# A transformer and Mamba block on one core: GpSimd's products by halves, fewer steps on VectorE, a new placement

## The chip, the core and the metric

The kernel runs on one core of a Trainium2 chip. The time is that of one launch in microseconds (us) on the device. The engines are PE (TensorE: matrix products, writes to PSUM), DVE (VectorE), ACT (ScalarE), POOL (GpSimd, which can't reach PSUM) and SP (SyncE, which here only issues DMAs). Each has its own queue of instructions that run in order; they wait for each other by semaphores. SBUF is the working memory of 128 partitions, PSUM holds the matrix products in eight banks of 512 f32 columns.

## What is computed

x has 32 images (batch entries) of 512 tokens and 256 features. It goes through a layer norm, attention (16 heads of 16, 4 heads of keys and values, causal), a gated feed-forward of 688, three Mamba layers, a residual sum, and a layer of 8 experts picked by the largest logit, with a second residual sum:

```python
x = x + attn_block(layernorm(x))          # attention, ffn, then 3 mamba layers
x = x + moe(layernorm(x))

def mamba_block(x, ...):
    xn = rmsnorm(x, nw); xz = xn @ win
    xb, z = xz[..., :D], xz[..., D:]
    xc = silu(dwconv(xb, cw, cb))         # 4 taps over time
    y = ssm(xc, ...)                      # h = a * h + b * x, per feature and state
    return x + y * silu(z) @ wout

def step(h, inp):                         # 512 steps, h is [256 features, 16 states]
    a, bb, xt, ct = inp
    h = a * h + bb * xt[..., None]
    y = jnp.sum(h * ct[:, None, :], axis=-1) + dskip * xt

logits = xt @ Wg.T; top1 = argmax(logits) # on the layer-normed x
y = y + (top1 == e) * (gelu((xhat * s + b) @ w1 + b1) @ w2 + b2)   # for each expert e
```

## The kernel before, in words

Features lie on the partitions in two halves (HF = 2) of 128, tokens along the columns (T = 512). The recurrence of a Mamba layer is cut into 16 units (NS). Each unit holds 32 features with 4 states on the partitions, twice, so it is a tile `state` of 128 x 2 x 512, one of a ring of NR = 5. A unit has these steps, with the name of its column in `UNITS`:

- `b`, `c` (SP): the rows of B and C are read from memory, each read serves two units (`brow`, `crow`, two buffers each).
- `drive` (POOL, line 1431): state = `urep` x `brow`, one product of 128 x 1024. For 4 of the 16 units (`OWN`) DVE makes it instead (line 1217, semaphore `u_made`).
- `decay` (ACT, line 975): exp of the step width times A into `dk`, one PSUM bank per half; a half may be written once the scan of the unit before has read it.
- `scan` (DVE, line 1224): the recurrence over time, by halves of 512 columns, in place.
- `weigh` (POOL, line 1419): state = state x `crow`, one product of 128 x 1024, after both scans.
- `sum` (PE, line 704): for every two units, a matrix product that adds the four states into `yb`. Only then is a place of the ring free for a new `drive`.

Around them stand the steps of a layer. CHAIN ends one: `gated` (DVE, y times silu(z)), `out` (PE, by half), `added` (DVE, to the residual `resid`). BEGIN starts the next one of another image: `square`, `root`, `stat`, `norm`, the projections `xb` and `z`, the convolution `conv`, `silus`, `rows`, `dl`, `soft`, `step` and `drive` (the step width and its product with the input, `mA`), which SP writes out (`put`) and reads back spread over the partitions (`spread`). All of these share one PSUM bank, `mb`. EXPERT holds the steps of the experts for one image and HEAD those of norm, attention and feed-forward for another; both share the three banks `hb`.

The order is written out by hand. Time is cut in half-units; a turn has 3 phases of 32 of them (TURN = 96), and in one turn each of three layers, on different images, runs its 16 units, while one image goes through HEAD and one through EXPERT. `CHAIN`, `BEGIN`, `DURING`, `EXPERT` and the lists `PLACE` say for every step and engine in which half-unit its instructions stand, and `UNITS` by how many half-units a unit's step runs ahead of (negative) or behind its slot. `run` walks the half-units and calls each engine's functions. The numbers order each engine's own queue only; across engines the semaphores decide.

The parts that the change touches:

- `x_x1` (line 1274): x0, the block's first input, is read back by SP (`x_x0`, line 636) into `hxn`, and DVE adds it to `resid`. `x_mean` then starts the experts' layer norm.
- `x_pick` (lines 1287 to 1292): the logits are copied from PSUM to the tile `lg` in SBUF, and five small operations of DVE find the first of the largest.
- `h_max` on PE and DVE (lines 851, 853, 1346): the maxima of q k for each of 16 heads and each of 4 blocks of 128 rows. `MAXB` puts the four blocks of one head, of 128, 384, 512 and 256 columns, in the three banks; each block takes a product, a mask (a product with `identb`) and a reduction on DVE.
- The loads: some 45 DMAs of weights, all issued by SP; x of the first image comes after them, when the first block of the program is over.

## Time and profile before

| | us |
|---|---|
| three runs, median (lowest to highest) | 9265.67 (9263.96 to 9268.0) |
| the profiled execution's own time | 9251.23 |
| its span, first to last instruction | 9249.4 |
| busy in the span: PE, DVE | 7103.7 (77%), 7346.7 (79%) |
| busy in the span: ACT, POOL | 5325.0 (58%), 6488.7 (70%) |
| mean granted clock of PE, share of full speed | 0.885 |
| chain that ended last: PE, DVE, ACT | 31%, 29%, 16% |
| chain: issue, DMA, POOL | 11%, 7%, 4% |

The profile is of one execution. Busy time is the time in which an engine works on an instruction. The chain is followed back from the last instruction to what released each one; its shares say through which engines the time ran. Here it changes engine all the time, so the shares name no single bound. The work repeats image after image, so one period in the middle of the span says most.

### The profile page before, as it was taken

To read this page: it belongs to the slowest core of one execution; us is meant where nothing else is said; L and a number is where in the kernel's file an instruction comes from. 1 tells how busy PE (TensorE), PEld (TensorE's weight loads), DVE (VectorE), ACT (ScalarE), POOL (GpSimd) and SP (SyncE) were. 2 spreads that over 40 slices of the span, in tenths; PEclk is the share of its full clock that TensorE was granted. 3 is DMA by queue.
4 is the path that set the end of the run, shared out by engine and by line. 5 is a ranking of instruction groups with operands and counts; after the bars stand their busy time and mean duration, and the time that the engine had idled before them with its cause. 6 is when DMAs were issued, how large, how long until landed. Compare 5 with 4: busy or idle time off the path is not lost.

```text
span 9249.4 us, 92985 instructions
## 1 busy us (share of the span) xinstructions
PE 7103.7 (77%) x30224; PEld 2700.4 (29%) x30224; DVE 7346.7 (79%) x8478; ACT 5325.0 (58%) x8387; POOL 6488.7 (70%) x2701
## 2 busy tenths in 40 slices
PE   5677788777778777788777788777788877788754
PEld 2223333223323222333322333322333322333311
DVE  2588888888888878888878888888888888888874
ACT  2455566565566565566565566565566565566542
POOL 0377777767777767777767777766777766777784
PEclk8888899988899888899888899888899988899976
DMA  2244443434443434343444343444443444443331
GB/s 52 74 115 123 118 121 110 128 105 119 118 122 114 122 111 120 113 129 110 117 114 120 111 132 106 117 115 119 117 126 107 118 114 118 119 124 109 114 119 52
DMA packets 668759, 1044.26 MB, mean 113 GB/s; under 512 B 93800, under 2 KB 240976, under 8 KB 668240
## 3 DMA queue, kind: packets, MB, share of 16 engines
q1 hardware_dynamic: 668272, 1038.31, 38.5%
q8 instruction: 239, 3.92, 0.2%
q14 instruction: 248, 2.03, 0.1%
HBM read 859.25 MB, written 178.78 MB: 112 GB/s over the span
## 4 chain that ended last, share of the span: by engine, by line
PE 31%; DVE 29%; ACT 16%; issue 11%; DMA 7%; POOL 4%; SPq 2%; DVEq 0%; POOLq 0%; ACTq 0%
DVE state L1224 9%; PE mb L682 9%; PE hb L682 8%; DVE parts L1346 5%; DMA kst<-qk_parts 5%; ACT prob L1151 4%; DVE state L1217 4%; DVE mb L1254 3%; PE hb L889 3%; ACT dk L975 2%; PE yb L704 2%; PE hb L872 2%; POOL state L1419 2%; PE hb L851 2%; DMA qk_parts<-parts 2%
## 5 line engine op out<-in xcount | busy, mean ns | idle before, releaser
L1419 POOL TENSOR_TENSOR state<-state,crow 128x1024 f32<-128x1024 f32 x1536 | 3758.3, 2453 | 1050.7 <-DVE state L1224 1012.6
L1224 DVE TENSOR_TENSOR_SCAN state<-dk,state 128x512 f32<-128x512 f32 x3072 | 3643.8, 1212 | 394.6 <-ACT dk L975 274.6
L1431 POOL TENSOR_TENSOR state<-urep,brow 128x1024 f32<-128x1024 f32 x1152 | 2796.5, 2428 | 1652.3 <-PE yb L704 836.4
L975 ACT ACTIVATE dk<-drep,aneg 128x511 f32<-128x511 f32 x3072 | 2086.8, 688 | 1622.4 <-DVE state L1224 1609.7
L704 PE MATMUL yb<-state,sum 128*32 128x512 f32 x6144 | 912.9, 669 | 364.2 <-POOL state L1419 364.2
L1346 DVE TENSOR_REDUCE parts<-hb 128x1 f32<-128x128 f32 (+3 forms) x2048 | 846.5, 482 | 264.3 <-PE hb L853 260.2
L851 PE MATMUL hb<-kst,qst 96*128 96x128 bf16 (+3 forms) x2048 | 611.8, 362 | 534.0 <-DMA kst<-qk_parts 339.1
L682 PE MATMUL mb<-xn,win 128*128 128x512 f32 x1536 | 832.5, 668 | 56.9 <-DVE xn L1245 41.2
L1151 ACT ACTIVATE prob<-hb 128x512 f32<-128x512 f32 (+1 forms) x1408 | 715.8, 559 | 80.6 <-PE hb L875 64.7
L682 PE MATMUL mb<-xc,wxd 128*128 128x512 f32 x768 | 523.2, 819 | 237.5 <-DVE delta_pad L1262 165.3
L1217 DVE TENSOR_TENSOR state<-urep,brow 128x1024 f32<-128x1024 f32 x384 | 683.1, 1779 | 0.0
L872 PE MATMUL hb<-qst,kst 128*128 128x512 bf16 (+3 forms) x2048 | 499.5, 306 | 123.9 <-ACT prob L1151 105.4
L682 PE MATMUL mb<-sz,wout 128*128 128x512 f32 x768 | 429.4, 687 | 158.5 <-DVE resid L1238 96.6
L1254 DVE SCALAR_TENSOR_TENSOR mb<-delta_pad,cw,mb 128x512 f32<-128x512 f32 x576 | 433.7, 753 | 136.2 <-ACT mb L1015 122.5
L853 PE MATMUL hb<-identb,maskk 128*128 128x128 bf16 x2048 | 512.8, 254 | 0.0
L851 PEld LDWEIGHTS hb<-kst,qst 96*128 96x128 bf16 x2048 | 215.1, 109 | 944.8 <-DVE parts L1346 507.9
L999 ACT ACTIVATE delta_pad<-mb 128x512 f32<-128x512 f32 x192 | 114.7, 597 | 650.0 <-PE mb L682 647.2
L682 PEld LDWEIGHTS mb<-xn,win 128*128 128x128 f32 x1536 | 291.0, 209 | 448.9 <-issue 315.6
L889 PE MATMUL hb<-prob,vp 128*32 128x512 f32 (+3 forms) x4096 | 382.3, 444 | 18.1 <-ACT parts L1160 17.5
L704 PEld LDWEIGHTS yb<-state,sum 128*32 128x32 f32 x6144 | 126.0, 113 | 886.5 <-POOL state L1419 579.2
L872 PEld LDWEIGHTS hb<-qst,kst 128*128 128x128 bf16 x2048 | 161.2, 97 | 666.8 <-ACT prob L1151 526.1
L875 PE MATMUL hb<-maskk,identb 128*128 128x128 bf16 (+2 forms) x1408 | 343.5, 244 | 0.0
(170 smaller groups left out, 9859.7 us busy)
## 6 DMA issues: line engine op xcount, KB each, us to landing
drep<-delta_input SPq DMA_DIRECT2D x768, 256.0 KB, 3.7
urep<-delta_input SPq DMA_DIRECT2D x768, 256.0 KB, 4.5
brow<-bc_rows SPq DMA_DIRECT2D x672, 256.0 KB, 3.1
crow<-bc_rows SPq DMA_DIRECT2D x672, 256.0 KB, 3.2
qst<-qk_parts SPq DMA_DIRECT2D x192, 256.0 KB, 9.2
delta_input<-delta_pad SPq DMA_DIRECT2D x192, 256.0 KB, 2.4
delta_input<-mA SPq DMA_DIRECT2D x192, 256.0 KB, 2.0
qk_parts<-parts SPq DMA_DIRECT2D x32, 1152.0 KB, 5.5
```

Of the source, the lines that this page charges most:

```text
L682: last = pe.matmul(dst, w[:, h, cols:cols + n], src[:, h, :], start=(h == 0), stop=(h == HF - 1))
L704: last = pe.matmul(yb[k * Q:(k + 1) * Q, bh, :], sum4[:], state[(u - 1 + k // 2) % NR][:, k % 2, :], start=False, stop=(n % 8 == 7))
L851: pe.matmul(hb[:, b, col:col + n], qst[0:KR, h, c * P:n], kst[0:KR, h // 4, 0:n], start=True, stop=False)
L872: pe.matmul(hb[:, w % 2, k * n:(k + 1) * n], kst[:, a, c * P:(c + 1) * P], qst[:, 4 * a + head, c * P:T], start=(k == 0), stop=False)
L975: act.activation(dk[:, half, 1:T], drep[bh][:, b + half, 1:T], ACT.Exp, scale=aneg[:, l, g, k:k + 1]).then_inc(u_decay, 1)
L1151: act.activation(v[:, heads[0] * n:(heads[-1] + 1) * n], hb[:, w % 2, 0:len(heads) * n], ACT.Exp, scale=SCALE).then_inc(h_p, 1)
L1217: dve.tensor_tensor(state[u % NR][:], urep[bh][:, b:b + 2, :], over_halves(brow[c % 2][:]), ALU.mult).then_inc(u_made, 1)
L1224: dve.tensor_tensor_scan(v, dk[:, half, :], v, 0.0, ALU.mult, ALU.add).then_inc(u_scanned, 1)
L1254: last = dve.scalar_tensor_tensor(out=mb[:], in0=delta_pad[:, h, k:k + T], scalar=cw[:, l, h, k:k + 1], in1=mb[:], op0=ALU.mult, op1=ALU.add)
L1346: last = dve.tensor_reduce(mx[:, c, h:h + 1], hb[:, b, col:col + (c + 1) * P], AX.X, ALU.max)
L1419: pool.tensor_tensor(v[:], v[:], over_halves(crow[c % 2][:]), ALU.mult).then_inc(u_weighed, 1)
L1431: pool.tensor_tensor(state[u % NR][:], urep[bh][:, b:b + 2, :], over_halves(brow[c % 2][:]), ALU.mult).then_inc(u_driven, 1)
```

## The change

- POOL's two products go by halves of 512 columns: `u_weigh` and `u_drive` run for `half` 0 and 1, `weigh` of a half waits for the scan of that half, and the counts of `u_weighed` and `u_driven` double for all who wait for them.
- The residual sum of x0 goes to PE: in the last layer `out` adds a product with `ident` to the accumulation in `mb`, and the step `x1` is gone.
- `x_pick` works on the logits where they are in PSUM; the copy and the tile `lg` are gone.
- The maxima: a list of 11 fills for each 4 heads, each in one bank, of (block, first head, number of heads): four heads' blocks of 128, two heads' of 256, one head's of 384 or 512. One mask and one reduction for each fill.
- The loads are issued by SP and ACT in turn, and x of the first image right behind them.
- `PLACE`, `CHAIN`, `BEGIN`, `DURING`, `EXPERT` and `UNITS` have new numbers. In DVE's list the maxima of heads 5 to 13 stand in half-unit 12 (before: no more than four heads in one). `step 1` goes from 26 to 21, `drive 1` from 28 to 24, `centre` of the experts from 5 to 7, `added` from 1 and 3 to 2 and 4.

The diff, cut to its core:

```diff
@@ MAXB
-        MAXB = [[(0, 0), (P, 2)], [(0, 3)], [(0, 1)]]
+        MAXB = [(0, 0, 4), (1, 0, 2), (2, 0, 1), (3, 0, 1), (2, 1, 1), (3, 1, 1), (1, 2, 2), (2, 2, 1), (3, 2, 1),
+                (2, 3, 1), (3, 3, 1)]
+        NM = len(MAXB) * NKV
...
+        def max_fills(h):
+            n = len(MAXB)
+            for f in range(h * NM // NH, (h + 1) * NM // NH):
+                c, first, heads = MAXB[f % n]
+                yield f, f // n, c, 4 * (f // n) + first, heads
@@ tables
-        UNITS = {"b": -10, "drive": -13, "decay": -4, "scan": -3, "c": -5, "weigh": -9, "sum": 4}
+        UNITS = {"b": -11, "drive": -14, "decay": -4, "scan": -3, "c": -7, "weigh": -10, "sum": 4}
@@ loads
-                for dst, src in loads:
+                for dst, src in loads[0::2]:
...
+                sp.dma_start(xio, x[0:1].rearrange("b (c p) d -> p (b c) d", p=P)).then_inc(h_x, 16)
...
+                act.wait_ge(s_wd0, 1)
+                for dst, src in loads[1::2]:
+                    with nc.allow_non_contiguous_dma(reason="small columns, once"):
+                        act.dma_start(dst, src).then_inc(s_load, 16)
@@ pe: m_out_
-                project(mb[:], wout[:, l], sz[e % 2], j * P).then_inc(m_out, 1)
+                last = project(mb[:], wout[:, l], sz[e % 2], j * P, end=l < NL - 1)
+                if l == NL - 1:
+                    pe.wait_ge(e_x0, 16 * (i + 1))
+                    last = pe.matmul(mb[:], ident[:], hxn[:, j, :], start=False, stop=True)
+                last.then_inc(m_out, 1)
@@ pe: x_mean
-                pe.wait_ge(e_x1, i + 1)
+                pe.wait_ge(m_res, HF * (RANK[i, NL - 1] + 1))
@@ pe: h_max
-                for b in range(NB):
-                    if h > 0:
-                        pe.wait_ge(h_mx, NB * (NH * j + h - 1) + b + 1)
...
+                for f, a, c, head, heads in max_fills(h):
+                    if f >= 3:
+                        pe.wait_ge(h_mx, NM * j + f - 2)
+                    n = (c + 1) * P
+                    v = hb[:, f % 3, 0:heads * n].rearrange("p (k n) -> p k n", k=heads)
+                    for k in range(heads):
+                        pe.matmul(v[:, k, :], qst[0:KR, head + k, c * P:n], kst[0:KR, a, 0:n],
+                                  start=(k == 0), stop=False)
+                    pe.matmul(v[:, :, n - P:n], maskk[:], identb[:].rearrange("p (a n) -> p a n", a=1)
+                              .broadcast_to([P, heads, P]), start=False, stop=True).then_inc(h_s, 1)
@@ dve: u_scan
-                elif half == 0:
-                    dve.wait_ge(u_driven, made(u + 1, False))
+                elif n not in OWN:
+                    dve.wait_ge(u_driven, 2 * made(u + 1, False) - 1 + half)
@@ dve: x_x1, x_pick
-            def x_x1(i):
-                dve.wait_ge(e_x0, 16 * (i + 1))
-                dve.wait_ge(m_res, HF * (RANK[i, NL - 1] + 1))
-                v = resid[i % 3]
-                dve.tensor_tensor(v[:], v[:], hxn[:], ALU.add).then_inc(e_x1, 1)
...
-                step(dve.tensor_copy(lg[:], hb[:, 2, 0:NC * NE].rearrange("p (c e) -> p c e", c=NC)))
+                lg = hb[:, 2, 0:NC * NE].rearrange("p (c e) -> p c e", c=NC)
@@ dve: h_max
+                for f, a, c, head, heads in max_fills(h):
+                    dve.wait_ge(h_s, NM * j + f + 1)
+                    dve.tensor_reduce(mx[:, c, head:head + heads],
+                                      hb[:, f % 3, 0:heads * (c + 1) * P].rearrange("p (k n) -> p k n", k=heads),
+                                      AX.X, ALU.max).then_inc(h_mx, 1)
@@ pool
-                if half:
-                    return
...
-                pool.wait_ge(u_scanned, HF * (u + 1))
+                pool.wait_ge(u_scanned, HF * u + half + 1)
...
-                pool.tensor_tensor(v[:], v[:], over_halves(crow[c % 2][:]), ALU.mult).then_inc(u_weighed, 1)
+                v = state[u % NR][:, half, :]
+                pool.tensor_tensor(v, v, crow[c % 2][:], ALU.mult).then_inc(u_weighed, 1)
...
-                pool.tensor_tensor(state[u % NR][:], urep[bh][:, b:b + 2, :], over_halves(brow[c % 2][:]), ALU.mult
+                pool.tensor_tensor(state[u % NR][:, half, :], urep[bh][:, b + half, :], brow[c % 2][:], ALU.mult
```

## Rows read from the trace of the kernel before

A busy-time row gives the stretch, its length, then for PE, PE's weight loads, DVE, ACT and POOL the busy us (and the instructions), the granted clock, the share of the DMA engines' time and GB/s. A row of waits gives the total us, the times and the longest. A timeline row gives start, length, engine, line, operation, tiles and how many were merged, and in brackets the idle time before it and what ended it; "SPq" is SP issuing a DMA. A row of the chain gives start, length and what ran. A group gives busy us and the mean ns of one, and behind the bar the idle time before its instructions. A row of one line or tile gives the shortest, median and longest duration in ns. A DMA row ends with KB each and us from issue to landing.

**Rows 1.** Busy times by stretch: the three phases of one image
```profile
3966.00:4040.70 74.70, 64.88 (x241) 24.00 (x237) 66.56 (x66) 50.76 (x77) 65.74 (x28) 1.00 0.36 119
4040.70:4135.00 94.30, 73.26 (x231) 28.50 (x232) 78.49 (x76) 55.39 (x80) 68.68 (x30) 0.88 0.36 123
4135.00:4242.60 107.60, 81.03 (x478) 31.04 (x477) 85.10 (x125) 60.01 (x107) 67.65 (x29) 0.85 0.45 111
```

**Rows 2.** Waits of DVE in one period, 4066.5 to 4343
```profile
DVE state L1224 <- ACT dk L975: 8.7, 8, 3.2
DVE parts L1346 <- PE hb L853: 7.2, 3, 6.1
...
DVE state L1224 <- POOL state L1431: 2.1, 2, 1.5
```

**Rows 3.** Chain of waits between 4240 and 4420: one piece
```profile
4419.63 13.88 DMA kst<-qk_parts
```

**Rows 4.** Groups of DVE's instructions by shape, whole span
```profile
L1217 DVE TENSOR_TENSOR state<-urep,brow 128x1024 f32<-128x1024 f32 x384 | 683.1, 1779 | 0.0
L1254 DVE SCALAR_TENSOR_TENSOR mb<-delta_pad,cw,mb 128x512 f32<-128x512 f32 x576 | 433.7, 753 | 136.2 <-ACT mb L1015 122.5
L1346 DVE TENSOR_REDUCE parts<-hb 128x1 f32<-128x512 f32 x512 | 348.7, 681 | 0.0
...
L1268 DVE TENSOR_TENSOR mA<-delta_pad,xc 128x512 f32<-128x512 f32 x192 | 199.8, 1041 | 0.2
L1358 DVE SCALAR_TENSOR_TENSOR parts<-parts,side,hrs 128x512 f32<-128x512 f32 x128 | 179.6, 1403 | 179.6 <-ACT hrs L1166 179.6
L1346 DVE TENSOR_REDUCE parts<-hb 128x1 f32<-128x128 f32 x512 | 144.6, 282 | 264.3 <-PE hb L853 260.2
...
L1238 DVE TENSOR_TENSOR resid<-resid,mb 128x512 f32<-128x512 f32 x192 | 127.6, 665 | 121.6 <-PE mb L682 121.6
...
L1245 DVE TENSOR_TENSOR xn<-resid,mb 128x1024 f32<-128x1024 f32 x96 | 116.5, 1213 | 34.9 <-ACT mb L958 34.9
```

**Rows 5.** Timeline of DVE: the residual sum, and eight maxima
```profile
4047.76 3.44 DVE L1274 TENSOR_TENSOR resid<-resid,hxn 128x1024 f32<-128x1024 f32 x1
...
4184.51 3.35 DVE L1346 TENSOR_REDUCE parts<-hb 128x1 f32<-128x128 f32 x8
```

**Rows 6.** Instructions of one line: POOL's product that drives a unit
```profile
L1431 POOL TENSOR_TENSOR state<-urep,brow x1152: 2332/2355/3380, 281.4 to 9180.3; 128x1024 f32<-128x1024 f32 x192
```

**Rows 7.** Timeline of PE and of SP's queue around out
```profile
4039.13 0.59 SPq L636 DMA_DIRECT2D hxn<-x_by_feature  x1
4042.05 1.98 PE L682 MATMUL mb<-sz,wout 128*128 128x512 f32 x4 [1.88 <-DVE sz L1232]
```

**Rows 8.** DMA issues of the same stretch: the reload of x0
```profile
hxn<-x_by_feature SPq DMA_DIRECT2D x1, 512.0 KB, 3.7
```

**Rows 9.** Instructions of one tile: the logits
```profile
L1287 DVE COPY lg<-hb x32: 166/166/191, 743.4 to 9211.7; 128x32 f32<-128x32 f32 x32
...
L1289 DVE TENSOR_TENSOR lg<-lg,lmx x32: 193/2131/2135, 743.8 to 9212.1; 128x32 f32<-128x32 f32 x32
```

**Rows 10.** Groups of POOL's instructions in one period
```profile
L1419 POOL TENSOR_TENSOR state<-state,crow 128x1024 f32<-128x1024 f32 x48 | 117.1, 2446 | 33.8 <-DVE state L1224 32.7 <-DMA crow<-bc_rows 1.0
L1431 POOL TENSOR_TENSOR state<-urep,brow 128x1024 f32<-128x1024 f32 x36 | 87.2, 2422 | 40.7 <-PE yb L704 27.6 <-DMA brow<-bc_rows 7.9 <-issue 5.2
```

**Rows 11.** Timeline of POOL's first microseconds: its smallest instructions
```profile
0.24 0.10 POOL L1457 MEMSET const-float32-0.0<- 128x1 f32 x1 [0.24 <-issue]
...
2.27 0.29 POOL L233 TENSOR_SCALAR_AFFINE_SELECT ident<-ident 128x128 f32<-128x128 f32 x1 [0.24 <-POOL sele L237]
```

**Rows 12.** Busy times by stretch: the loads at the start
```profile
0.00:45.00 45.00, 0.00 (x0) 0.00 (x0) 7.73 (x21) 1.28 (x1) 3.06 (x13) 1.00 0.80 162
```

**Rows 13.** Timeline of the start: the first image's x
```profile
57.13 0.38 SPq L647 DMA_DIRECT2D parts<-in_L_attn_x_dram  x1
60.83 1.97 PE L816 MATMUL hb<-ident,parts 128*128 128x128 f32 x8 [12.09 <-DMA parts<-in_L_attn_x_dram]
```

More of the change, by code:

```diff
@@ L500, in layered_block_kernel @@
-        assert all(len(v) == len(HEAD) and list(v) == sorted(v) for v in PLACE.values())
-        CHAIN = [("dve", 0, "gated"), ("dve", 1, "added", 0), ("dve", 3, "added", 1), ("pe", 4, "out", 0), ("pe", 5, "out", 1)]
-        BEGIN = [("act", 4, "square"), ("act", 5, "root"), ("pe", 6, "stat"), ("dve", 6, "norm"), ("pe", 8, "xb", 0),
-                 ("act", 8, "pad", 0), ("act", 10, "pad", 1), ("pe", 11, "xb", 1), ("act", 11, "zcopy", 0),
-                 ("pe", 13, "z", 0), ("act", 13, "zcopy", 1), ("act", 13, "tap"), ("dve", 13, "conv", 0),
-                 ("act", 14, "silus"), ("dve", 14, "conv", 1), ("pe", 15, "z", 1), ("act", 16, "row"),
-                 ("sp", 18, "keep"), ("act", 18, "soft", 0), ("pe", 19, "rows"), ("dve", 19, "step", 0),
-                 ("pe", 20, "dl", 0), ("dve", 20, "drive", 0), ("sp", 21, "put", 0, 0), ("sp", 21, "put", 1, 0),
-                 ("sp", 21, "spread", 0, 0, 0), ("sp", 21, "spread", 0, 0, 1), ("sp", 21, "spread", 0, 0, 2), ("sp", 21, "spread", 0, 0, 3), ("sp", 21, "spread", 1, 0, 0), ("sp", 21, "spread", 1, 0, 1), ("sp", 21, "spread", 1, 0, 2), ("sp", 21, "spread", 1, 0, 3), ("pe", 21, "dl", 1),
-                 ("act", 21, "soft", 1), ("sp", 25, "put", 0, 1), ("dve", 26, "step", 1),
-                 ("dve", 28, "drive", 1), ("sp", 29, "put", 1, 1), ("act", 31, "diag")]
@@ new lines, in layered_block_kernel @@
+        assert all(len(v) == len(HEAD) and list(v) == sorted(v) for v in PLACE.values())
+        CHAIN = [("dve", 0, "gated"), ("dve", 2, "added", 0), ("dve", 4, "added", 1), ("pe", 4, "out", 0), ("pe", 5, "out", 1)]
+        BEGIN = [("act", 4, "square"), ("act", 6, "root"), ("pe", 7, "stat"), ("dve", 7, "norm"), ("pe", 9, "xb", 0),
+                 ("act", 9, "pad", 0), ("act", 11, "pad", 1), ("pe", 11, "xb", 1), ("act", 12, "zcopy", 0),
+                 ("pe", 13, "z", 0), ("act", 14, "zcopy", 1), ("act", 14, "tap"), ("dve", 14, "conv", 0),
+                 ("dve", 14, "conv", 1), ("act", 15, "silus"), ("act", 15, "row"), ("pe", 16, "z", 1),
+                 ("sp", 16, "keep"), ("act", 18, "soft", 0), ("pe", 18, "rows"), ("sp", 18, "put", 0, 0),
[4 rows of a table added]
+                 ("act", 21, "soft", 1), ("sp", 21, "put", 0, 1), ("dve", 21, "step", 1),
+                 ("dve", 24, "drive", 1), ("sp", 25, "put", 1, 1), ("act", 26, "diag")]
@@ new lines, in layered_block_kernel @@
+        DURING = [("sp", 1, "spread", 0, 1, 0), ("sp", 1, "spread", 0, 1, 1), ("sp", 1, "spread", 0, 1, 2),
+                  ("sp", 1, "spread", 0, 1, 3), ("sp", 1, "spread", 1, 1, 0), ("sp", 2, "spread", 1, 1, 1),
+                  ("sp", 3, "spread", 1, 1, 2), ("sp", 3, "spread", 1, 1, 3)]
+        EXPERT = [("sp", 0, "x0"), ("dve", 7, "centre"), ("act", 7, "square"), ("pe", 8, "mean"), ("pe", 9, "logits"),
+                  ("dve", 9, "pick"), ("pe", 9, "var"), ("act", 10, "root"), ("dve", 11, "scale"),
+                  ("act", 11, "root2"), ("dve", 11, "norm"), ("act", 11, "turned"), ("pe", 11, "turn"),
+                  ("act", 12, "gelus"), ("dve", 13, "masked"), ("sp", 13, "store"), ("pe", 14, "up", 0),
@@ L518, in layered_block_kernel @@
                   ("pe", 14, "up", 1), ("pe", 14, "up", 2), ("pe", 14, "up", 3), ("dve", 14, "final"),
-                  ("sp", 15, "store"), ("act", 15, "fetch"), ("pe", 16, "down"), ("pe", 18, "back")]
+                  ("act", 15, "fetch"), ("pe", 16, "down"), ("pe", 18, "back")]
         def ends_before(i, l):
@@ L618, in m_spread @@
                     else:
-                        sp.wait_ge(u_driven, made(last, False))
+                        sp.wait_ge(u_driven, 2 * made(last, False))
                         if made(last, True):
@@ L679, in pe_program, with project @@
         def pe_program(pe):
-            def project(dst, w, src, cols, n=P):
+            def project(dst, w, src, cols, n=P, end=True):
                 for h in range(HF):
-                    last = pe.matmul(dst, w[:, h, cols:cols + n], src[:, h, :], start=(h == 0), stop=(h == HF - 1))
+                    last = pe.matmul(dst, w[:, h, cols:cols + n], src[:, h, :], start=(h == 0),
+                                     stop=(end and h == HF - 1))
                 return last
```

61 lines of the change are left out of this document (20 added, 41 removed), and 26 rows, old and new, of tables (BEGIN, PLACE).

## The prediction

> **What bounds the kernel now.** I read the busy times in three stretches first. Between two ends of a layer step (the products `sz<-sz,yb` of `gated`) the kernel repeats three phases of 74.7, 94.3 and 107.6 us, 276.6 us for one image [rows 1]. There are 32 images, so 31 such periods make 8575 of the 9249.4 us of the span; the rest is the first image's head and the last one's tail. In a period DVE is busy for 230.2 us (83%), PE 219.2, POOL 202.1, ACT 166.2, the sums of the three rows [rows 1]. No engine is at its limit over the period, but in the 74.7 us phase DVE (66.6) and POOL (65.7) both nearly are. The granted clock is 1.00 there and 0.88 and 0.85 in the others, so a faster kernel need not lose clock: it is highest where PE is busiest.
>
> Next the waits of DVE in one period: decay factors from ACT 8.7 us, the first maxima 7.2, POOL's products only 2.1 [rows 2]. The maxima wait for a reload of q and k that takes 13.9 us on the chain of waits [rows 3]; the change leaves that transfer as it is. So DVE has some 46 us of idle time in a period, spread over many short waits on serial chains (through the banks `hb` and `mb`), and time taken from DVE comes back in full only where DVE is what the chain runs through.
>
> Last I compared DVE's instructions of one shape with each other. A 128x1024 operation with one operand in PSUM takes 1.213 us, a 128x512 one 0.665 and a three-operand one 0.753 [rows 4]. With both operands in SBUF the means are 1.779 (`u_made`), 1.041 (`mA`) and 1.403 (`h_normalise`) [rows 4]: these wait at an instruction of POOL. The residual sum `x1` shows it whole: 3.44 us [rows 5] where 1.21 would do, one whole product of POOL (2.355 us, median) more. POOL pays too, its longest products are 3.38 us [rows 6].
>
> **The change, part by part, for one image.** Less time is written with a minus.
>
> Residual: `x1` goes, 3.4 us of DVE [rows 5]. PE gets two more matmuls of 128x512 f32. Two such matmuls take 1.98 us in `out` [rows 7], so 0.99 each, 2.0 together, in the chain gated, out, added. On DVE it is -3.4, on the chain -1.4; I take the middle, -2.4. `out` now also waits for the reload of x0. That DMA is issued at 4039.13 behind the row loads of SP's queue and lands 3.7 us later, at 4042.8, and `out 0` starts at 4042.05 and would need it at 4044.0 [rows 7, 8]: hidden with 1.2 us to spare. If that cover goes, all of PE stands still, since the waiting matmul has the phase's sums, statistics and projections behind it; I put it at 0 to +2, taken 0. With `x1` gone the mean waits for the last `added` alone.
>
> Logits: the first comparison takes 2.13 us in most images and 0.19 at best, so -1.9; the copy of 0.17 goes as well [rows 9]. Together -2.1. The new operands in PSUM can't meet POOL's products, as the 1.213 us form shows [rows 4].
>
> Maxima: the columns stay the same, the instructions go from 64 to 44. The forms of 128 and 512 columns take 0.282 and 0.681 us [rows 4], so 1.04 ns a column and 0.15 us fixed; eight of them in a row (2560 columns, 2.66 us by that slope) take 3.35 us [rows 5], 0.09 each, since they overlap. 20 fewer are -1.7 (at most -3.0). PE's 20 masking matmuls fewer are off the path.
>
> Halves: now a wait at POOL lasts for at most one half product. The waits are (1.779-1.213)x12 = 6.8, (1.041-0.665)x6 = 2.3 and (1.403-0.753)x4 = 2.6 us, 11.7 in all [rows 4]. With products half as long they are at best halved, -5.8; at worst nothing is gained, since twice as many products come up in the same time. I take -5. A scan also starts when its half is made, and the sum at a phase's end waits for a half product fewer: of the 2.1 us in [rows 2] I take -1, and of 3 x 1.2 us at the three phase ends -2 (0 to -4 together).
>
> POOL's price: 84 products a period (48 and 36 [rows 10]) become 168. No row shows a product of 512 columns. The nearest rows are a fill of 128x1, 0.10 us, and a selection of 128x128, 0.29 us whole [rows 11]; a split can hardly gain, since each half is still the whole loop over its columns. I take 0.10, the row with next to no columns in it, and keep 0 and 0.29 for the range. 84 x 0.10 = 8.4 us go into POOL's idle time of 33.8+40.7 us [rows 10]. Only the short phase is tight: 28 x 0.10 = 2.8 of its 9.0 us; I charge +1 (0 to +4).
>
> The Trainium skill, GPSIMD Engine Reference, section 3.1, speaks against this split: it gives 4497 ns for a product of 2048 columns. Two of this trace's 1024-column products take 2 x 2355 = 4710, so by that page a split costs an estimated 0.21 us, 17.9 us a period and 6.0 in the short phase. By it the sum below would lose up to 3.2 us an image and the time would be about 8970.
>
> Placement: all the steps stand anew between the scans. DVE: nine heads' maxima come in one block (before, at most four between two scans), some 14 us without a scan, which moves scans to the attention steps, where DVE waits today for ACT. `step 1` and `drive 1` come four or five half-units sooner, the expert's `centre` two later. On SP's queue `b` and `c` keep their order to each other and to `x0`, `store` and the spreads, so nothing new waits there. While the block runs, POOL stops when its two products of lookahead are made; the phase has 40 us of POOL idle for that [rows 1]. I can't read a size from rows; I bound it by the waits that it could remove, the 8.7 us on ACT [rows 2], -6, and by one more stall of the size of the largest that stands, the 7.2 us [rows 2], +5, and take -2.
>
> Sum: -2.4-2.1-1.7-5-1-2+1-2 = -15.2. DVE is busy for 83% of the period and only there does its time count, which gives -12.6; I take -12.5.
>
> Start, once: the loads take the first 45 us, in which the DMA engines were 0.80 busy, 36 us of full work [rows 12]; two issuing queues can win 45-36-2 = 7 at most (2 for the last landing), I take 5. x of the first image is asked for at 57.13 and used at 60.83 [rows 13]; it is there earlier now, -3.7.
>
> Total: 9249.4 - 31 x 12.5 - 8.7 = 8853 us of span, 8855 as a time (the profiled execution took 9251.23 with a span of 9249.4). The median of the three runs before is 9265.67, 14.4 above it, so I forecast 8869.
>
> **Rivals.** All on the same footing, 9266 less 9 for the start.
> - Locks don't shrink: DVE's two-SBUF operations wait as long as now, because they meet twice as many products. For it: the wait always ends at POOL's instruction end; against: the remainder of one is what is waited for. 12.5-5x0.83 = 8.3 an image: 9000.
> - The chain holds: DVE's saved time turns into waits for ACT and PE. For it: DVE is idle for 46 us and the chain's longest pieces are transfers [rows 3] and PE; against: the removed pieces of `x1` and the logits are on it. Left are 1.4+2.1+1: 4.5 an image, 9117.
> - The idle shrinks as well (placement at its good end, all of the halved waits): 17 an image, 8730.
> - Slower: POOL becomes the bound of the short phase. It has 9.0 us of room for 28 more products, 0.32 us each. Were the fixed part of a half 0.9 us, the phase would grow by 28x0.9-9 = 16 us, the other two (25.6 and 40 us of room) would hide it and keep 8 of gain: +8 an image, 9505. It decides from 0.6 us, where the growth of 8 eats the gain. Against it: both nearest rows are far below [rows 11].
> - It doesn't do what it says: the new placement loses what the edits give, say by the x0 wait: 9257.
>
> **How the numbers follow.** Forecast (10 to 15 an image, 8790 to 8950) 0.44; locks 0.13; chain 0.15; idle shrinks 0.16; slower 0.09; nothing 0.03. The range goes from 8720 to 9130, which takes in the first four and the bounds above, and leaves out 0.12 and the tails. Faster, same and slower by 0.2% (18 us, about what a measurement of this kernel can tell): 0.88, 0.03, 0.09.
>
> **What would show it.** A period of 264 us. POOL's halves at 1.25 to 1.30 us, 168 a period, POOL 210 busy. `u_made` at a mean near 1.5, `mA` 0.85. No comparison of 2 us in `pick`. The maxima 44 an image. If the halves take over 1.5 us, or the matmul with `ident` waits for the x0 DMA, or the first maxima's wait grows from 7 us to 12 or more, the forecast is wrong and the place is named.

## The result, and the profile after

The changed kernel takes 9250.64 us (median of 20 runs, 9233.25 to 9271.74) and the one before 9267.28 (20 runs on the same chip): a ratio of 0.9981, 95% interval 0.9974 to 0.9988. It is 17 us faster, just inside the 0.2% that I had called no change; I had forecast 8869, and the range ended at 9130. The profiled execution took 9271.74, the longest of the 20 and 21 us above their median, with a span of 9270.0; the one profiled before took 9251.23, below its median. So the two traces differ by 21 us the other way than the medians do.

Engines and chain, from the page of the changed kernel:

```profile
PE 7131.7 (77%) x29584; PEld 2655.9 (29%) x29712; DVE 7106.0 (77%) x7774; ACT 5341.7 (58%) x8387; POOL 6941.5 (75%) x5389
...
POOL 28%; issue 25%; PE 15%; DVE 12%; DMA 10%; ACT 7%; SPq 2%; POOLq 0%; DVEq 0%; ACTq 0%
```

DVE lost 240.7 us of busy time (7.5 an image), POOL gained 452.8 (14.2 an image), and POOL's share of the chain went from 4 to 28%. The three phases of one image, as in [rows 1]:

```profile
4042.80:4135.10 92.30, 73.47 (x248) 28.04 (x244) 72.96 (x73) 55.44 (x80) 73.40 (x59) 0.92 0.39 124
4135.10:4245.20 110.10, 80.22 (x449) 29.68 (x452) 83.61 (x106) 60.01 (x106) 76.29 (x60) 0.85 0.47 113
4245.20:4319.20 74.00, 65.17 (x235) 23.99 (x233) 63.55 (x67) 51.12 (x77) 67.13 (x52) 0.95 0.35 116
```

Together 276.4 us, where [rows 1] had 276.6. So this period did not move; over the 29 in the middle of each trace the mean is 277.5 us here and 276.7 before. In the period above DVE is busy 10 us less in it (220.1 against 230.2) and idle 10 us more; POOL is busy for 216.8, where I had forecast 210. Groups by shape, to set beside [rows 4] and [rows 10]:

```profile
L1432 POOL TENSOR_TENSOR state<-state,crow 128x512 f32<-128x512 f32 x3072 | 3991.0, 1310 | 691.0 <-DVE state L1248 688.3
L1444 POOL TENSOR_TENSOR state<-urep,brow 128x512 f32<-128x512 f32 x2304 | 3119.6, 1354 | 1581.1 <-PE yb L723 942.7
...
L1241 DVE TENSOR_TENSOR state<-urep,brow 128x1024 f32<-128x1024 f32 x384 | 640.9, 1669 | 17.5 <-PE yb L723 17.4
L1278 DVE SCALAR_TENSOR_TENSOR mb<-delta_pad,cw,mb 128x512 f32<-128x512 f32 x576 | 434.7, 755 | 282.7 <-ACT mb L1039 268.7 <-issue 0.2
...
L1292 DVE TENSOR_TENSOR mA<-delta_pad,xc 128x512 f32<-128x512 f32 x192 | 202.7, 1056 | 0.2
L1376 DVE SCALAR_TENSOR_TENSOR parts<-parts,side,hrs 128x512 f32<-128x512 f32 x128 | 142.1, 1110 | 159.1 <-ACT hrs L1190 159.1
...
L1380 DVE TENSOR_TENSOR parts<-parts 128x512 f32<-128x512 f32 x64 | 73.8, 1154 | 2.2
```

`u_made` fell from 1779 to 1669 ns, where half a wait would be 1496; `mA` didn't shorten (1041 to 1056); `h_normalise` did (1403 to 1110). The last row had hardly waited before (692 ns in the profile of before) and now does. By the prediction's own reckoning the waits at POOL are 12x0.456 + 6x0.391 + 4x0.357 + 2x0.462 = 10.2 us an image; they were 11.7. And the convolution's wait for ACT grew from 122.5 us [rows 4] to 268.7, 4.6 an image. It comes with the new placement and not with the time saved on DVE: by the same view it is 120.8 in `b_edits` (old placement) and 277.4 in `a_whole` (new placement), two kernels described below.

DVE's waits in one period, as [rows 2]:

```profile
DVE state L1248 <- ACT dk L999: 9.4, 7, 3.2
DVE parts L1363 <- PE hb L877: 8.4, 2, 8.0
DVE mb L1278 <- ACT mb L1039: 7.6, 5, 2.3
```

The start did what was forecast; x is used at 51.05 and not at 60.83 [rows 13]:

```profile
51.05 1.94 PE L839 MATMUL hb<-ident,parts 128*128 128x128 f32 x8 [8.43 <-PEq L215]
```

### The profile page after: what moved, and what is told of

Same layout as the page of the kernel before. It is cut to its first block, busy times and chain, and to the rows that moved or that the text cites. A ratio compares the mean times of both kernels' runs of the same rounds, so it can differ in the third digit from the quotient of the medians.

```text
span 9270.0 us, 97622 instructions
## 1 busy us (share of the span) xinstructions
PE 7131.7 (77%) x29584; PEld 2655.9 (29%) x29712; DVE 7106.0 (77%) x7774; ACT 5341.7 (58%) x8387; POOL 6941.5 (75%) x5389
## 4 chain that ended last, share of the span: by engine, by line
POOL 28%; issue 25%; PE 15%; DVE 12%; DMA 10%; ACT 7%; SPq 2%; POOLq 0%; DVEq 0%; ACTq 0%
POOL state L1432 16%; POOL state L1444 12%; DVE state L1248 6%; DMA kst<-qk_parts 5%; PE mb L700 4%; DMA qk_parts<-parts 2%; PE hb L700 2%; DVE state L1241 2%; ACT prob L1175 2%; PE hb L706 1%; PE yb L723 1%; DMA crow<-bc_rows 1%; ACT dk L999 1%; PE hb L913 1%; DMA hxn<-x_by_feature 1%
## 5 line engine op out<-in xcount | busy, mean ns | idle before, releaser
L1432 POOL TENSOR_TENSOR state<-state,crow 128x512 f32<-128x512 f32 x3072 | 3991.0, 1310 | 691.0 <-DVE state L1248 688.3
L1444 POOL TENSOR_TENSOR state<-urep,brow 128x512 f32<-128x512 f32 x2304 | 3119.6, 1354 | 1581.1 <-PE yb L723 942.7
L1363 DVE TENSOR_REDUCE parts<-hb 128x1 f32<-128x384 f32 (+3 forms) x1408 | 791.5, 633 | 264.5 <-PE hb L877 263.3
L875 PE MATMUL hb<-kst,qst 96*128 96x128 bf16 (+3 forms) x2048 | 576.0, 346 | 434.6 <-DMA kst<-qk_parts 333.2
L700 PE MATMUL mb<-xn,win 128*128 128x512 f32 x1536 | 768.7, 623 | 122.3 <-DVE xn L1269 105.2
L700 PE MATMUL mb<-xc,wxd 128*128 128x512 f32 x768 | 565.7, 878 | 220.2 <-DVE delta_pad L1286 202.1
L1241 DVE TENSOR_TENSOR state<-urep,brow 128x1024 f32<-128x1024 f32 x384 | 640.9, 1669 | 17.5 <-PE yb L723 17.4
L1278 DVE SCALAR_TENSOR_TENSOR mb<-delta_pad,cw,mb 128x512 f32<-128x512 f32 x576 | 434.7, 755 | 282.7 <-ACT mb L1039 268.7
L896 PE MATMUL hb<-qst,kst 128*128 128x384 bf16 (+3 forms) x1920 | 449.4, 300 | 106.9 <-ACT prob L1175 92.4
L875 PEld LDWEIGHTS hb<-kst,qst 96*128 96x128 bf16 x2048 | 180.4, 104 | 880.3 <-DVE parts L1363 443.3
L700 PEld LDWEIGHTS mb<-xn,win 128*128 128x128 f32 x1536 | 270.2, 195 | 506.4 <-issue 268.7
L877 PE MATMUL hb<-identb,maskk 128*128 128x128 bf16 (+2 forms) x1408 | 388.3, 276 | 0.0
```

The lines of the kernel that those rows point to most:

```text
L700: last = pe.matmul(dst, w[:, h, cols:cols + n], src[:, h, :], start=(h == 0), stop=(end and h == HF - 1))
L875: pe.matmul(v[:, k, :], qst[0:KR, head + k, c * P:n], kst[0:KR, a, 0:n], start=(k == 0), stop=False)
L896: pe.matmul(hb[:, w % 2, k * n:(k + 1) * n], kst[:, a, c * P:(c + 1) * P], qst[:, 4 * a + head, c * P:T], start=(k == 0), stop=False)
L1241: dve.tensor_tensor(state[u % NR][:], urep[bh][:, b:b + 2, :], over_halves(brow[c % 2][:]), ALU.mult).then_inc(u_made, 1)
L1363: dve.tensor_reduce(mx[:, c, head:head + heads], hb[:, f % 3, 0:heads * (c + 1) * P].rearrange("p (k n) -> p k n", k=heads), AX.X, ALU.max ...
L1432: pool.tensor_tensor(v, v, crow[c % 2][:], ALU.mult).then_inc(u_weighed, 1)
```

## The experiments

Each was timed in five rounds beside the kernel before; the runs of before had medians of 9264.78 to 9270.65 us, so differences of some 10 us between kernels of different rounds mean little. The added memsets and reductions write to a spare tile. The letters A, B, C and so on name theories, which the expectations explain.

### One part alone, and all but one

**b_halves**: before, with POOL's products by halves (the hunks of `u_weigh`, `u_drive` and their counts).

```diff
-                v = state[u % NR]
-                pool.tensor_tensor(v[:], v[:], over_halves(crow[c % 2][:]), ALU.mult).then_inc(u_weighed, 1)
+                v = state[u % NR][:, half, :]
+                pool.tensor_tensor(v, v, crow[c % 2][:], ALU.mult).then_inc(u_weighed, 1)
```

> The kernel before with POOL's products by halves and nothing else; placement as before. Theory A (POOL's price gives the gain back: in the trace of after two halves take 2.45 us from start to start where one whole product took 2.31, and the period's POOL time grew by some 14 us): slower than before by 2 to 8 us a period, 9330 to 9520. Theory B (serial chains hold the period and neither POOL nor DVE matters much): within 20 us of before. Theory C (the halves' shorter waits pay, and the new placement loses it): 9150 to 9220.

Measured: 9380.56 us, 1.0121 (1.0104 to 1.0139), 111 slower, in the range of theory A. `u_made` stays at a mean of 1791 ns.

**a_whole**: the changed kernel with this diff the other way round, for both products.

> The changed kernel with whole products of POOL again, the new placement kept. A: faster than after by 4 to 10 us a period, 8930 to 9120. B: within 20 us of after, 9230 to 9270. C: slower than after.

Measured: 9139.62 us, 0.9859 (0.9843 to 0.9874): 111 us faster than the changed kernel, and the fastest of all here, 20 us above the top of A's range.

**b_edits**: before, with `x1` on PE, the logits in PSUM, the maxima by fills and the loads on two queues; old placement, whole products.

> The kernel before with every edit but the halves and the new placement: residual by PE, logits in PSUM, maxima of several heads, loads on two queues. DVE loses 3.4+2.1+1.7 = 7.2 us of work a period. A: the saved work comes back, 5 us a period and 8 at the start, about 9100. B: DVE's saved time becomes waiting, 9240 to 9260 (the start only).

Measured: 9232.21 us, 0.9960 (0.9947 to 0.9972). 37 us, of which some 10 are the start: close to theory B, far from A. The time saved on DVE (250 us over the run) shows as waits. Idle time before the `added` sums grew from 121.6 to 176.1 us, before the experts' `centre` from 2.1 to 67.0, and before the scans for ACT from 274.6 to 318.7.

**a_oldplace**: everything but the placement.

> The changed kernel with the placement tables of before (without the step x1). A: the placement matters little, 9230 to 9300. C (the new placement is what loses): 9050 to 9180. If the new placement is what makes the halves bearable, 9350 or more.

Measured: 9318.59 us, 1.0054 (1.0040 to 1.0067), in none of the three ranges.

The four close a square. The halves cost 111 us on the kernel before, 86 on `b_edits`, 111 on `a_whole`. The placement gives 93 us with whole products and 68 with halves. The edits give 37. So the change is -37 -93 +111, and it is the halves that give back what the rest wins. Theory C (the placement loses) falls.

### What of the halves costs

**a_tick** and **a_tick2**: `a_whole`, with one or two memsets of one column behind each product of POOL: more time on POOL, and no split.

```diff
                 pool.tensor_tensor(v[:], v[:], over_halves(crow[c % 2][:]), ALU.mult).then_inc(u_weighed, 1)
+                pool.memset(tick[:, u % 16:u % 16 + 1], 0.0)
```

> The changed kernel with whole products (9139.6 us), and behind each of GpSimd's 84 products of a period a memset of one column (0.10 us in the trace of before): as many instructions as the halves make, but no product is split. Theory A (what the halves cost is GpSimd's time alone, because its order of work is on the path): 84 x 0.10 = 8.4 us of GpSimd a period against the 84 x 0.14 = 11.8 us that the halves add, so 0.71 of their 111 us: 9219 us, 9190 to 9250. Theory D (it is what the split changes: four instructions in the order drive, weigh, drive, weigh, a second half of the drive that stands behind the wait of the first half's weighing, and twice as many meetings with VectorE at the shared port): a memset adds nothing of that, 9135 to 9165 us.

> As a_tick, with two memsets of one column behind each product of GpSimd, so some 2 x 0.098 us for each of 2688 products, 528 us of GpSimd time more than a_whole (after has 500 more, a_order 411). Theory T (GpSimd has room for some 250 us in the run, as a_tick with 264, a_drivehalf with 189 and a_weighhalf with 233 cost only 10, 6 and 20 us, and past that every us counts in full or in half): 9230 to 9290 us, like the changed kernel. Theory D (what costs is that both products are split, so that drives and weighings take turns or stand in each other's way; mere GpSimd time is nearly free, 10 us for 264): 9155 to 9175 us.

Measured: 9149.94 (0.9871, 0.9857 to 0.9885) and 9161.06 us (0.9887, 0.9873 to 0.9900), 10 and 21 us over `a_whole`. The groups of POOL's instructions of `a_tick2`:

```profile
L1440 POOL MEMSET tick<- 128x1 f32 x1536 | 150.6, 98 | 0.0
...
L1454 POOL MEMSET tick<- 128x1 f32 x1152 | 112.6, 98 | 0.0
```

By these rows the memsets of `a_tick2` are 526 us. But their records overlap each other and the products. The timeline of POOL in `a_tick2`, then in `a_whole`:

```profile
2663.85 2.34 POOL L1452 TENSOR_TENSOR state<-urep,brow 128x1024 f32<-128x1024 f32 x1
2666.13 0.09 POOL L1454 MEMSET tick<- 128x1 f32 x1
2666.16 0.09 POOL L1455 MEMSET tick<- 128x1 f32 x1
2666.22 2.35 POOL L1438 TENSOR_TENSOR state<-state,crow 128x1024 f32<-128x1024 f32 x1
```
```profile
2659.46 2.35 POOL L1437 TENSOR_TENSOR state<-state,crow 128x1024 f32<-128x1024 f32 x1
2661.77 2.35 POOL L1449 TENSOR_TENSOR state<-urep,brow 128x1024 f32<-128x1024 f32 x1
```

Two memsets put the next product 2.37 us behind the last and not 2.31. That is some 0.07 us for two (the median distance of neighbouring starts is 2.39 and 2.32), 5.9 us an image and not 16.5. POOL's busy time grew by 166 us over `a_whole` (6542.4 to 6708.8), where the halves add 399. So `a_tick2` puts less than half of the halves' time on POOL, and its 21 us don't say what all of it costs. D's times, 9135 to 9165 and 9155 to 9175, hold. Theory T, which expects little up to some 250 us of POOL and a rise behind it, is not refuted.

**a_drivehalf**, **a_weighhalf**: only the one product or only the other by halves. **a_order**: both, in the order drive, drive, weigh, weigh, and not by turns.

> The changed kernel with its 48 (of the profile's two groups, the one of L1444: 36) drives of a period by halves and the weighing whole. 36 of the 84 extra instructions. Theory A: 36/84 of the 111 us over 9139.6, 9187 us, 9175 to 9200. Theory D, in which the turns of drive and weigh cost: with the weighing whole there are no turns, 9140 to 9165 us.

> The changed kernel with the drive whole and the 48 weighings of a period by halves. 48 of the 84 extra instructions. Theory A: 48/84 of 111 us over 9139.6, 9203 us, 9190 to 9215. Theory D: no drive stands behind a weighing's wait, and the weighing of the first half can begin one scan earlier: 9125 to 9165 us.

> The changed kernel (9250.6 us), its halves issued as drive, drive, weigh, weigh and not by turns. As many instructions and as much GpSimd time. Theory A: the same time, 9240 to 9260 us. Theory D: the second drive no longer stands behind a weighing that waits for a scan, so VectorE's second scan is released earlier; a third to a half of the 111 us comes back, 9195 to 9215 us.

Measured: 9145.97 (0.9870, 0.9858 to 0.9883), 9159.63 (0.9881, 0.9868 to 0.9893) and 9240.78 us (0.9972, 0.9956 to 0.9987). One product split costs 6 us, the other 20, both 111: far from a sum. Theory A, by which each split would cost its share, misses both (9175 to 9200 and 9190 to 9215); for `a_order` its range, 9240 to 9260, holds. Theory D had the time of both memset kernels and of both single splits, but what it gave as the reason, the turns, isn't it: the other order brings back 10 us of 111, where D expected a third or more.

`a_drivehalf` has the very `u_made` of the changed kernel (1669 ns) and runs at the speed of `a_whole`, so the longer `u_made` alone isn't it either. POOL's busy time in the profile and the median time, both over those of `a_whole`:

| | POOL busy, us | time, us |
|---|---|---|
| `a_tick` | +84 | +10 |
| `a_drivehalf` | +156 | +6 |
| `a_tick2` | +166 | +21 |
| `a_weighhalf` | +204 | +20 |
| the changed kernel | +399 | +111 |
| `a_order` | +403 | +101 |

Up to some 200 us POOL's time is nearly free, the next 200 cost 80 to 90. That is the form of theory T. But both kernels with +400 also have both products split, and no run puts 400 us on POOL without that. So T (POOL's time past its room) and the two splits acting together both stand, and these runs don't tell them apart.

### How DVE is held up

In the timeline of the changed kernel one instruction of DVE stands out. DVE, then POOL, in the same stretch:

```profile
2670.76 8.20 DVE L1241 TENSOR_TENSOR state<-urep,brow 128x1024 f32<-128x1024 f32 x1 [0.35 <-PE yb L723]
2679.00 1.22 DVE L1248 TENSOR_TENSOR_SCAN state<-dk,state 128x512 f32<-128x512 f32 x1
...
2671.71 1.27 POOL L1444 TENSOR_TENSOR state<-urep,brow 128x512 f32<-128x512 f32 x1
2672.93 1.28 POOL L1432 TENSOR_TENSOR state<-state,crow 128x512 f32<-128x512 f32 x1
2674.16 1.27 POOL L1444 TENSOR_TENSOR state<-urep,brow 128x512 f32<-128x512 f32 x1
2675.38 1.28 POOL L1432 TENSOR_TENSOR state<-state,crow 128x512 f32<-128x512 f32 x1
2676.61 1.27 POOL L1444 TENSOR_TENSOR state<-urep,brow 128x512 f32<-128x512 f32 x1
```

`u_made` takes 1.2 us by itself and ends 1.1 us after POOL's last half (2677.88). It had to let the rest of one half and five more go by, which followed each other without a gap, and got in only when POOL had nothing left. That period is 284.8 us long, the one before 276.8 and the one after 274.8. The shortest, median and longest `u_made` of the changed kernel and of `a_whole`, and the residual sum of `b_halves`:

```profile
L1241 DVE TENSOR_TENSOR state<-urep,brow x384: 1199/1616/9691, 293.3 to 9208.4; 128x1024 f32<-128x1024 f32 x192
```
```profile
L1241 DVE TENSOR_TENSOR state<-urep,brow x384: 1191/1219/3424, 300.2 to 9076.0; 128x1024 f32<-128x1024 f32 x192
```
```profile
L1274 DVE TENSOR_TENSOR resid<-resid,hxn x32: 1225/1602/8947, 743.0 to 9365.9; 128x1024 f32<-128x1024 f32 x32
```

In `a_whole` nothing is held for longer than one whole product (3.42 - 1.2 = 2.2 us). With halves, 4 of 384 `u_made` take over 8 us, and in `b_halves` 22 take 4.3 to 9.7 us and 8 of the 32 residual sums 8.9. Long holds occur behind whole products too, but in the 13 traces with whole products there are only two: one of 10.3 us in `a_own2`, and this one in `b_x1`:

```profile
2388.99 7.25 DVE L1221 TENSOR_TENSOR state<-urep,brow 128x1024 f32<-128x1024 f32 x1
2390.51 2.33 POOL L1417 TENSOR_TENSOR state<-state,crow 128x1024 f32<-128x1024 f32 x1
2392.81 2.33 POOL L1429 TENSOR_TENSOR state<-urep,brow 128x1024 f32<-128x1024 f32 x1
```

It too ends 1.1 us after the last of POOL's products (2395.14). So halves make the long holds frequent, and don't alone make them possible. Nor are the holds most of the 111 us: `a_order` has a single one, of 12.1 us in its last 80 us, and is 101 us slower than `a_whole`.

The Trainium skill (SBUF — State Buffer, "SBUF: two separate sides") calls the pair of ports that the two engines share an exclusive lock, which a VectorE operation with two SBUF inputs and a GpSimd operation hold for a whole instruction. The trace agrees on the lock, and shows a wait for more than one instruction: six for 8.2 us, and by the same 1.225 us a half seven for 9.7.

**after_tick**: the changed kernel with a memset behind each half.

> The changed kernel (9250.6 us) with a memset of one column (0.10 us) behind each half product of GpSimd. Theory K (VectorE's operations with both operands in SBUF can't start between two half products that follow each other without a gap: one waited for seven of them, 8.2 us; a memset between gives it the opening): no such instruction above 3.5 us, the periods of 283 us go, 9225 to 9245 us. Theory A (GpSimd's time counts): 168 more memsets are 16.5 us a period, 9290 to 9350 us.

(The seven in it should be six: the rest of one and five.)

Measured: 9275.49 us, 1.0006 (0.9997 to 1.0015), 25 us over the changed kernel. No `u_made` is above 2.45 us any more, and the periods of 283 us are gone. But one `mA` of 9.05 us waited for seven halves with a memset behind each, so the memset is no sure opening. The changed kernel has only four long holds, and `a_order` lost three of them without any memset; that the gap ends them, as theory K has it, is not shown. POOL's busy time rose by 206 us (6941.5 to 7147.6), 6.4 an image and not 16.5. Neither theory had the time.

### Why saved time brings nothing

**b_x1**, **b_pick**, **b_max**: before with one edit.

```diff
+                if l == NL - 1:
+                    pe.wait_ge(e_x0, 16 * (i + 1))
+                    last = pe.matmul(mb[:], ident[:], hxn[:, j, :], start=False, stop=True)
```
```diff
-                step(dve.tensor_copy(lg[:], hb[:, 2, 0:NC * NE].rearrange("p (c e) -> p c e", c=NC)))
+                lg = hb[:, 2, 0:NC * NE].rearrange("p (c e) -> p c e", c=NC)
```
```diff
-        MAXB = [[(0, 0), (P, 2)], [(0, 3)], [(0, 1)]]
+        MAXB = [(0, 0, 4), (1, 0, 2), (2, 0, 1), (3, 0, 1), (2, 1, 1), (3, 1, 1), (1, 2, 2), (2, 2, 1), (3, 2, 1),
+                (2, 3, 1), (3, 3, 1)]
```

> The kernel before with the residual sum on TensorE alone; placement of before, whole products. The prediction's term: -2.4 us a period, times 0.83, times 31: -62 us, some 9205 us. The chain alone (its -1.4): -36, 9230. Theory B (time saved on VectorE comes back as waits): 9250 to 9270 us.

> The kernel before with the logits compared where they lie, in PSUM. The prediction's term: -2.1 us a period, times 0.83, times 31: -54 us, some 9212 us. Theory B: 9250 to 9270 us.

> The kernel before with its maxima by several heads at once, 44 instructions an image for 64. The prediction's term: -1.7 us a period, times 0.83, times 31: -44 us, some 9222 us. Theory B: 9250 to 9275 us, the maxima's wait for the reload of q and k grows by what is saved.

Measured: 9258.10 us (0.9985, 0.9976 to 0.9994), 9272.42 (1.0004, 0.9996 to 1.0013) and 9251.15 (0.9980, 0.9971 to 0.9989): 13, -2 and 20 us, where the prediction's terms made 62, 54 and 44. `b_x1` and `b_max` lie in the range of theory B, `b_pick` 2 us above it. The edits do what they say: DVE's busy time falls by 136, 56 and 58 us, and the first comparison of the logits in `b_pick` takes 0.2 us each time:

```profile
L1288 DVE TENSOR_TENSOR hb<-hb,lmx x32: 198/199/200, 750.2 to 9244.8; 128x32 f32<-128x32 f32 x32
```

The lengths of the periods are part of the answer. I took the starts of the last layer's gated product, 29 intervals between neighbours in the middle of each trace. Before: 27 of 276.3 to 276.8 us, two of 279.5. `b_edits`, with 7.8 us an image less on DVE: all 29 from 276.2 to 276.8. The changed kernel: most near 276.4, five of 282.7 to 284.8 (in three of them stands an `u_made` of 8.2 us). `a_whole`: most near 273.1. So in these traces most periods are 273.1 or 276.5 long, some 279.5 or 283, about 3.4 us apart. It does not hold as sharply everywhere: in `a_order` and `a_own2` 15 and 19 of the 29 are more than 0.4 us away from each of these lengths. To test it I put time on the chain: reductions of 512 columns ahead of the last layer's gated product, two on `b_edits` (**b_edits_d2**), four (**b_edits_d4**), two on `a_whole` (**a_whole_d2**).

```diff
+                    if h == 0 and l == NL - 1:
+                        for k in range(2):
+                            dve.tensor_reduce(tick[:, 2 * (i % 4) + k:2 * (i % 4) + k + 1], v, AX.X, ALU.max)
                     dve.tensor_tensor(v, v, yb[:, h, :], ALU.mult).then_inc(m_yg, 1)
```

> The kernel b_edits (9232.2 us) with two reductions of 512 columns (some 0.65 us each) on VectorE directly ahead of the last layer's gated product, where TensorE waits for it: 1.3 us more on the chain, once an image. Theory S (an image's period takes only lengths 3.4 us apart, 273.1, 276.5, 279.9 us in the traces, so that a change on the chain counts for nothing until it is worth a step): the period stays at 276.5, 9225 to 9245 us. Theory L (what is added to the chain is added to the time): 31 x 1.3 = 40 us, 9272 us, 9262 to 9282.

> The same with four reductions, 2.6 us more on the chain once an image. Theory S: either still no change (9225 to 9245) or, if 2.6 us pass the step, 279.9 us in most images, 31 x 3.4 = 105 us: 9325 to 9345. Theory L: 31 x 2.6 = 81 us, 9313 us, 9300 to 9322.

> The kernel a_whole (9139.6 us) with the same two reductions, 1.3 us once an image. Theory S: 273.1 us a period as before, 9135 to 9150, or, if its room to the step is smaller, a part of the images at 276.5. Theory L: 9180 us, 9170 to 9190.

Measured: 9272.75 (1.0002, 0.9993 to 1.0011), 9337.80 (1.0070, 1.0057 to 1.0082) and 9201.16 us (0.9925, 0.9911 to 0.9939), so +41, +106 and +62. By the time of the whole run, L is right for the first (40), S for the second (105), neither for the third, in which most periods went from 273.1 to 276.5. By the single periods S has the form in the first two: the timeline of the gated product in `b_edits_d2`, then in `b_edits_d4`:

```profile
1818.61 1.27 DVE L1254 TENSOR_TENSOR sz<-sz,yb 128x512 f32<-128x512 f32 x2
2095.15 1.27 DVE L1254 TENSOR_TENSOR sz<-sz,yb 128x512 f32<-128x512 f32 x2
2375.04 1.27 DVE L1254 TENSOR_TENSOR sz<-sz,yb 128x512 f32<-128x512 f32 x2
2654.68 1.27 DVE L1254 TENSOR_TENSOR sz<-sz,yb 128x512 f32<-128x512 f32 x2
2931.37 1.27 DVE L1254 TENSOR_TENSOR sz<-sz,yb 128x512 f32<-128x512 f32 x2
```
```profile
4072.71 1.27 DVE L1254 TENSOR_TENSOR sz<-sz,yb 128x512 f32<-128x512 f32 x2
4352.38 1.27 DVE L1254 TENSOR_TENSOR sz<-sz,yb 128x512 f32<-128x512 f32 x2
```

The differences are 276.54, 279.89, 279.64, 276.69, and 279.67. Of 29 periods of `b_edits_d2` 20 are 276.4 to 276.8 and 9 are 279.5 to 280.0; in `b_edits_d4` all are 279.7 to 280.1. A small delay doesn't lengthen a period by itself, it makes some periods a step longer.

What goes with it is TensorE's clock. Busy times by stretch of the kernel before, the same two places in two neighbouring periods (the granted clock is the third number from the end):

```profile
3766.20:3780.20 14.00, 9.64 (x28) 3.25 (x26) 13.86 (x11) 5.59 (x8) 14.00 (x7) 1.00 0.55 189
3781.20:3787.20 6.00, 6.00 (x17) 3.93 (x17) 5.93 (x7) 2.36 (x3) 5.89 (x3) 0.50 0.55 175
...
4042.70:4056.70 14.00, 9.63 (x28) 3.25 (x26) 13.86 (x11) 5.59 (x8) 14.00 (x7) 1.00 0.52 187
4057.70:4063.70 6.00, 6.00 (x17) 3.93 (x17) 5.93 (x7) 2.36 (x3) 5.89 (x3) 0.50 0.50 176
```

The clock falls from 2.4 to 1.2 GHz at the same point, 17 us into the period, in both, and its later changes stand at nearly the same points too. In the changed kernel the first fall comes some 60 us into a usual period, but 33 us into the three that hold an `u_made` of 8.2 us and 18 us into the other two long ones. That the clock's changes make the steps is my reading; no run here sets the clock by itself.

### Can the better version be bettered

**a_own3**, **a_own2**: `a_whole` with three or two of the 16 driven units of a layer on DVE, not four.

```diff
-        OWN = (4, 7, 12, 15)
+        OWN = (4, 7, 12)
```

> The kernel a_whole (9139.6 us) with three of each layer's sixteen driven units on VectorE instead of four: VectorE -3 x 1.41 = -4.2 us an image, and 3 meetings at the lock fewer; GpSimd +3 x 2.46 = +7.4 us, which a_tick2 (+16.5 us an image for +21 us in all) shows to be nearly free. Theory S (steps): one step less, 269.7 us a period in most images, 9030 to 9060 us, or, if 3.4 us on the chain aren't reached, no change, 9130 to 9150. Theory A (GpSimd's time counts where it stands in a row with VectorE's scans): 9150 to 9250 us.

> The same with two units on VectorE: VectorE -8.5 us an image, GpSimd +14.8. Theory S: one or two steps less, 9010 to 9060 us, or no change. Theory A: GpSimd would be busy for some 77 of the 74 us of the short phase, so that phase grows by 5 us or more: 9250 to 9350 us.

Measured: 9168.21 (0.9892, 0.9879 to 0.9906) and 9208.13 us (0.9935, 0.9921 to 0.9950), 29 and 69 slower than `a_whole`. No step is won, so S falls; the first lies in A's range (9150 to 9250), the second is below it. POOL's busy time rose by less than the expectations reckon, 3.9 and 7.6 us an image (6666.9 and 6787.1 us against 6542.4), and DVE's fell by 3.9 and 8.1. So 3.9 us less on DVE don't pay for 3.9 more on POOL: the time rises by 0.9 and 2.2 us a period. `a_whole` stays the best.

## Why the prediction was wrong, point by point

The step that failed first is the one by which the sum was turned into time: "DVE is busy for 83% of the period and only there does its time count". Busy share says nothing of what a saved us is worth. The edits took 7.8 us an image from DVE, and the mean period of `b_edits` fell by 0.2 us (276.7 to 276.5); the changed kernel took 7.5, and its usual period is 276.4. The second step that failed is the term for the halves, "I take -5" and "I charge +1": together they cost 111 us, 3.6 a period. My rival "the chain holds", at 0.15, had the mechanism, but even it left 4.5 us an image.

- **Halves, lock waits** ("I take -5"): 11.7 to 10.2, so -1.5, and 12x0.578 + 6x0.139 + 4x0.385 + 2x0.445 = 10.2 in `b_halves` on the old placement. The rival "locks don't shrink" was right, for the reason it gave (twice as many products come up) and for one that I had excluded: "a wait at POOL lasts for at most one half product". Waits for six and seven halves occurred. With whole products and the new placement they are 12x0.198 + 6x0.600 + 4x0.241 + 2x0.032 = 7.0 us, from the means of `a_whole` (its groups by shape):

```profile
L1241 DVE TENSOR_TENSOR state<-urep,brow 128x1024 f32<-128x1024 f32 x384 | 541.7, 1411 | 12.8 <-PE yb L723 12.7
...
L1292 DVE TENSOR_TENSOR mA<-delta_pad,xc 128x512 f32<-128x512 f32 x192 | 242.8, 1265 | 0.2
...
L1376 DVE SCALAR_TENSOR_TENSOR parts<-parts,side,hrs 128x512 f32<-128x512 f32 x128 | 127.2, 994 | 149.8 <-ACT hrs L1190 149.8
...
L1380 DVE TENSOR_TENSOR parts<-parts 128x512 f32<-128x512 f32 x64 | 46.3, 724 | 2.2
```

- **Halves, POOL's price** (0.10 us a split, +1): in the timeline of the changed kernel five starts span 4.90 us, 1.225 for a half, 2.45 for two; a whole product in `a_whole` starts 2.31 to 2.32 us before the next. So some 0.14 a split, 11 us an image for 8.4 forecast; busy time, which counts POOL's own waits, grew by 14.2. The size of the split was nearly right, and what it does to the period was not: the mean of 29 periods is 273.3 us in `a_whole` and 277.5 in the changed kernel, and 31 x 4.2 = 130 us of the 132 between the two spans. Most of it is that the usual period is 276.4 and not 273.1, the rest five periods near 283, three of them with an 8.2 us hold. The rival "POOL becomes the bound" named the right engine with another price; whether its mechanism, POOL running out of room, is the right one is what theory T leaves open.
- **Price of a split by the Trainium skill**: the 0.21 us that I had estimated from the Trainium skill (GPSIMD Engine Reference, section 3.1) is above the 0.14 measured, and the 8970 us worked out from it missed as well.
- **x1 on PE**: DVE -4.3 (136 us over 32 images), more than the -3.4 forecast. It gave 13 us and not 62. The cover of the x0 DMA held in `b_x1` (2.3 us of waits in the whole run) and in `a_whole` (6.0), but not fully in the changed kernel: there PE's matmuls wait 8.6 us for it and their weight loads 31.9, 1.3 us an image. I had taken 0 and named this wait as a sign of being wrong.
- **Logits, maxima**: -1.8 us of DVE an image each, for 2.1 and 1.7 forecast; nothing and 20 us of time.
- **Placement** (-2, between -6 and +5): 93 us / 31 = -3.0 with whole products, 68 / 31 = -2.2 with halves. The size was right and is the largest gain of all, but the reason was not: the waits for ACT that I had bounded it by did not shrink (318.7 us before the scans of `b_edits`, 341.6 in `a_whole`). What did shrink are the lock waits, from 10.3 us an image in `b_edits` to 7.0, which I hadn't thought of.
- **Start** (-8.7): x is used 9.8 us earlier. Right. It is more than half of the 17 us that are left in the end.

Open: whether the halves cost 111 us by POOL's time past its room or by what two splits do together; what makes the two long periods without a hold; and whether the clock makes the steps.

## What to carry to other kernels

Before adding up what edits save, look at the lengths of neighbouring periods in the trace: where they take a few values only, a saving can be worth nothing (7.8 us of VectorE time an image here), and a small delay can cost a whole step (2.6 us gave 3.4 here). And undo the parts of a composite change one at a time: here one of them cost 111 us and hid a gain of 1.4%. Splitting the instructions of the engine that holds a shared port makes more meetings at the port: their sum fell from 11.7 to 10.2 us an image on the old placement and rose from 7.0 to 10.2 on the new one. And before an added instruction is taken as so much time, look at the distance between the starts of its neighbours, and not only at its own record.

## What was not expected of the hardware

- A VectorE operation with both operands in SBUF can wait for six consecutive half products of GpSimd (8.2 us for 1.2), and once 12.1 us in `a_order`, and also for several whole ones (7.25 us in `b_x1`, 10.3 in `a_own2`). With whole products that is rare: two cases in 13 traces, against 22 `u_made` in `b_halves` alone. With a memset behind each half no `u_made` was above 2.45 us, but one `mA` took 9.05.
- The periods of a kernel whose engines wait for each other in a ring came out mostly at 273.1, 276.5 or 279.9 us, with the granted clock falling at nearly the same points of each period of one length. Why is not shown.
- A memset of one column on GpSimd has a record of 98 ns, but put the next product only some 0.035 us later: 526 us of records added 166 us of busy time and 21 us to the run.
